# Output bias and causal mask of the maxima: from TensorE matmuls to VectorE adds

## The chip, the cores and the metric

One core of one Trainium2 chip runs the whole program. The metric is device time of one execution, in microseconds (us). The engines are TensorE (PE in the profile, PEld for its weight loads), VectorE (DVE), ScalarE (ACT), GpSimd (POOL) and SyncE (SP), which issues the DMAs. Each has a queue of its own that runs in order; they meet at semaphores.

## What is computed

A transformer block on x of 4 x 1024 x 256, in float32: causal attention with 16 heads of 16 channels, then a feed-forward part with a Hadamard transform.

```python
# attention, on the layer norm of x
scores = einsum('bhqd,bhkd->bhqk', q, k) / sqrt(16)
scores = where(tril, scores, -inf)
out = softmax(scores) @ v
out = out @ Wo.T + bo                       # the output bias
x = x + layernorm(attention)
# feed-forward, on the layer norm of x
hidden = fwht(silu(x @ W1.T) * (x @ W3.T))
x = x + layernorm(hidden @ W2.T)
```

## The kernel before

The 64 heads (4 batches of 16) are worked on in 16 head groups of four, t = 0 to 15. A projection in full precision is three float32r matmuls of high and low halves (`split_products`, L597 to L605). The program is unrolled into bodies t = -1 to 20. A body has 12 steps s, each with two places, and every engine's queue is written out in the same order of steps (`body`, L750 for PE, L898 for ScalarE, L1067 for VectorE, L1204 for GpSimd). What runs in body t:

- the scores of head group t: `scores` (L707), the exponentials on ScalarE (`exps`, L867), the causal mask of the probabilities on GpSimd (`mask`, L1170), and the product with V (`pv`, L722), one step later;
- the row maxima of head group t + 1, one body ahead. There are 24 pieces k for a head group (`piece`, L176), two in each step: a piece is 128 queries by up to 512 keys, for two heads in two neighbouring PSUM banks. PE makes the product (`max_piece`, L686, matmul at L694). 16 of the 24 pieces end in the causal diagonal; for these `mask_piece` (L699) adds a mask of -1e30 to their last 128 columns by a matmul of the bfloat16 identity with `maskB` into the open accumulation, one for each of the two heads (L704). VectorE then takes the maximum (`reduce_piece`, L1036; L1045, or L1042 for two pieces of the first head groups together). Of the 12 pieces of the first six steps 11 have a mask, of the 12 of the last six 5 (pieces 12, 14, 16, 18 and 19);
- the front part (layer norm, Q, K and V) for a token tile of 256 five tiles ahead, in the bodies up to 10;
- the attention output of tile t - 4, in bodies 4 to 19: VectorE multiplies it by the reciprocals (`normalise_o`, L1005) and splits off its low half (`oc_lo`), PE makes the output projection ("attn"), ScalarE copies it from PSUM into `an` (L839 by way of L807), VectorE takes its statistics;
- the feed-forward part of tile t - 5, from body 5 on: 8 blocks "ffn", whose gate goes through a tanh on ScalarE (L848) and two multiplies on VectorE (L1030, L1033), and the down projection (L679).

So bodies 4 to 14 make the maxima of head groups 5 to 15. Bodies 5 to 10 have a front part and a feed-forward part, bodies 11 to 14 only the latter, body 4 only the former. Bodies 16 to 20 have neither scores nor maxima, only the last token tiles.

The bias of the output projection is part of the matmul: a 128 x 128 tile of ones times `bo_r`, whose first row holds the bias (high and low half) and whose other rows are zero, added to each half tile at L657.

PSUM has one bank for the product with V and a ring of seven (`RING`) for all else. `ring_of_banks` (L198) gives every use its bank or pair of banks in the order of use, least recently used first, and PE waits before each use until the former user's reader is done (`wait_for_banks`, L614; for maxima the reader is VectorE's reduction, semaphore `m_red`; for scores the exponentials).

Of the kernel before, what the change touches and what calls it, by code (L numbers as in the profile page):

```python
# [20 lines left out]
F32 = mybir.dt.float32  # L21
# [6 lines left out]
P = 128  # L28
# [202 lines left out]
def block(nc, x, wqT, wkT, wvT, woT, bo, w1T, w3T, w2T, had, ident, upper, out):  # L231
    ctx = ExitStack()
    with ctx:
# [23 lines left out]
        wo = [sb(f"wo_{n}", [P, KC, D], F32R) for n in ("hi", "lo")]  # L257
        bo_r = [sb(f"bo_{n}", [P, D], F32R) for n in ("hi", "lo")]
        ones = sb("ones", [P, P], F32R)
        w13 = [sb(f"w13_{n}", [P, 2, KC, H], F32R) for n in ("hi", "lo")]  # L260
# [37 lines left out]

        hadF, upF, bo_row = On[:, 0, 0:P], On[:, 0, P:2 * P], On[0:1, 1, 0:D]
        raw_wo = raw[:, 1536:2048].rearrange("p (k n) -> p k n", k=KC)  # L300
# [74 lines left out]
        vg_set = sem("vg_set")  # L375
        m_full, m_red = sem("m_full"), sem("m_red")

# [33 lines left out]
        def _(sp):  # L411
# [150 lines left out]
            for dst, src in ((hadF, had), (upF, upper), (raw_wo, woT.rearrange("(k p) n -> p k n", p=P)),  # L562
                             (bo_row, bo.rearrange("(o n) -> o n", o=1))):
                sp.dma_start(dst, src).then_inc(rest_in, 16)
# [31 lines left out]
        def _(pe):  # L596
# [22 lines left out]
            def x_part(kind, j, i, n):  # L619
# [31 lines left out]
                elif kind == "attn":  # L651
                    if i == 0:
                        pe.wait_ge(c_ohi, c + 1)
                        pe.wait_ge(c_olo, c + 1)
                    split_products(half, oT, wo, slice(i * P, (i + 1) * P), slice(0, D), KC, stop=False)
                    for n in range(2):
                        mm = nc.tensor.matmul(half, ones[:], bo_r[n][:], start=False, stop=(n == 1))  # L657
                    done = c_attn
# [27 lines left out]
            def max_piece(t, par, k):  # L686
                p, i, r, k0, w, diag = piece(t, k)
                for part in NEEDS[maxima_shared(t)][k]:
                    pe.wait_ge(stacked[par][part][p], 32 * (t // 2 + 1))
                if not second_of_four(t, k):  # L690
                    wait_for_banks("max", k, t)
                for half in range(2):
                    lo = 64 * half
                    mm = nc.tensor.matmul(max_banks(k, t)[:, half, :], Qs[par][lo:lo + 48, p, i * P:(i + 1) * P],  # L694
                                          Ks[par][lo:lo + 48, p, k0:k0 + w], start=True, stop=not diag)
                    if not diag:
                        mm.then_inc(m_full, 1)

            def mask_piece(t, k):  # L699

                _, _, _, _, w, diag = piece(t, k)
                if diag:
                    for half in range(2):
                        nc.tensor.matmul(max_banks(k, t)[:, half, w - P:w], identB[:], maskB[:],  # L704
                                         start=False, stop=True).then_inc(m_full, 1)
# [84 lines left out]
            def bodies(t, *rest):  # L790
                if t == 4:
                    pe.wait_ge(w2_set, 1)
                    pe.wait_ge(lo_set, 5)
                    pe.wait_ge(w13_set, 3)
# [10 lines left out]
        def _(act):  # L805
# [3 lines left out]
            def x_reader(kind, j, n, reused=True):  # L809
# [22 lines left out]
                elif kind == "maxT":  # L832
                    act.wait_ge(m_T, after(m_T, 2 * u + j + 1))
                    act.wait_ge(mrow_in[j], after(mrow_in[j], 64 * u))
                    copy(mrow[:, j, :], whole[0:32, 0:P]).then_inc(m_row, 1)
                elif kind == "attn":
                    act.wait_ge(c_attn, after(c_attn, c + 1))
                    act.wait_ge(c_x1, after(c_x1, c))
                    copy(an, halves).then_inc(c_raw, 1)  # L839
                elif kind == "ln2T":  # L840
# [45 lines left out]
            def late_weights():  # L886
                act.wait_ge(rest_in, 64)
                act.wait_ge(small_set, 1)
                copy(bo_r[0][0:1, :], bo_row).then_inc(hi_set, 1)
                copy(wo[0][:], raw_wo).then_inc(hi_set, 1)  # L890
# [63 lines left out]
        def _(dve):  # L954
# [56 lines left out]
            def x_reader(kind, j, n):  # L1011
# [48 lines left out]
            def split(n):  # L1060
                dst, src, hi = ((wqk[1][:, :, 0:D], raw_q, wqk[0][:, :, 0:D]), (wqk[1][:, :, D:2 * D], raw_k, wqk[0][:, :, D:2 * D]),
                                (wv[1][:], raw_v, wv[0][:]), (bo_r[1][0:1, :], bo_row, bo_r[0][0:1, :]),
                                (wo[1][:], raw_wo, wo[0][:]))[n]
# [3 lines left out]
            def body(t, par, second, maxima, front, wo_stage, ffn_stage):  # L1067
# [4 lines left out]
                for s in range(NS):  # L1072
                    if (t, s) == (-1, 4):
                        split(3)
                        split(4)
                    m = (2 * s, 2 * s + 1) if maxima else ()
# [49 lines left out]
            nc.vector.memset(mhalf[:], -0.5)  # L1126
            nc.vector.memset(ones[:].bitcast(F32), 1.0)
            for n in range(2):
                nc.vector.memset(bo_r[n][:].bitcast(F32), 0.0)
            nc.vector.memset(spare[:], 0.0).then_inc(small_set, 1)  # L1130
# [158 lines left out]
```

## Time and profile before

| | us |
|---|---|
| median of 3 runs | 932.66 (931.1 to 934.44) |
| the profiled execution | 931.87 |
| its span, first to last instruction | 929.9 |
| busy: PE, VectorE, ScalarE, GpSimd | 868.5, 641.6, 524.1, 317.9 |
| mean granted TensorE clock | 0.986 |

A line of the timeline gives start, duration, engine, source line, operation, output and inputs by their names, how many instructions are merged, and in brackets how long the engine was idle before it and whom it waited for. The start of one line to the start of the next is what an instruction takes in its queue; the duration given is longer for matmuls, since they overlap. A grouped line gives the count, busy time, mean duration in ns, and the idle time of the engine before such instructions.

### The profile page before, as it was taken

The numbers are of one execution on the slowest core, as the hardware profiler recorded it, in microseconds if no ns is written. First come the engines' busy times: TensorE is split into PE (matmuls) and PEld (weight loads), VectorE is DVE, ScalarE is ACT, GpSimd is POOL, SyncE is SP. The second block draws the span as 40 slices with busy tenths as digits, with TensorE's granted clock in tenths as the row PEclk, the third lists the DMA queues.
The fourth block names the chain that finished last, engine by engine and source line by source line (L and its number), as shares of the span: only waits on it lengthen the run. The fifth ranks groups of instructions, "written<-read, shape, count | busy, mean of one in ns | idle before, by whom it ended". The sixth has DMA issues, their size and how long they took to land.

```text
span 929.9 us, 18845 instructions
## 1 busy us (share of the span) xinstructions
PE 868.5 (93%) x6928; PEld 587.5 (63%) x6928; DVE 641.6 (69%) x1306; ACT 524.1 (56%) x909; POOL 317.9 (34%) x533
## 2 busy tenths in 40 slices
PE   4988899899999999999999999999999999998996
PEld 4745445344476676667666676657565656688996
DVE  6767876868876777767677776776777684366553
ACT  3334665665656565656557565656566575744443
POOL 1217422322332323234242323333333434344444
PEclk9988999999999999999999999999999999999998
DMA  4656264243423232322324232122121212121100
GB/s 144 206 174 230 63 217 142 76 135 101 131 79 121 82 126 82 110 77 63 121 86 133 71 109 85 56 67 73 55 75 55 86 55 70 44 64 48 47 13 23
DMA packets 79308, 88.20 MB, mean 95 GB/s; under 512 B 12785, under 2 KB 61554, under 8 KB 79218
## 3 DMA queue, kind: packets, MB, share of 16 engines
q1 hardware_dynamic: 79218, 87.00, 29.7%
q8 instruction: 56, 0.92, 0.4%
q14 instruction: 34, 0.28, 0.1%
HBM read 48.43 MB, written 38.01 MB: 93 GB/s over the span
## 4 chain that ended last, share of the span: by engine, by line
PE 66%; DVE 13%; ACT 10%; issue 5%; POOL 3%; DMA 2%; SPq 1%; POOLq 0%; DVEq 0%; ACTq 0%
PE Rp L602 23%; PE Vp L735 12%; PE Rp L717 10%; PE Rp L679 8%; PE Rp L694 8%; DVE m L1045 6%; ACT Pt L878 6%; PE Rp L704 4%; ACT work L863 1%; DVE st L961 1%; POOL hh_lo L1188 1%; DVE work L1033 1%; DVE hw L1030 1%; POOL rs L1160 1%; DVE work L973 1%
## 5 line engine op out<-in xcount | busy, mean ns | idle before, releaser
L1045 DVE TENSOR_REDUCE m<-Rp 128x2 f32<-128x1024 f32 (+3 forms) x344 | 338.8, 1000 | 89.7 <-PE Rp L694 59.9
L878 ACT ACTIVATE Pt<-Rp 128x1024 f32<-128x1024 f32 (+2 forms) x352 | 292.0, 838 | 99.8 <-PE Rp L717 94.8
L717 PE MATMUL Rp<-Qs,Ks 50*128 50x512 f32 (+3 forms) x768 | 167.0, 439 | 6.2 <-DVE m L1045 3.2
L735 PE MATMUL Vp<-Pt,Vg 128*32 128x512 f32 (+3 forms) x1536 | 167.6, 501 | 3.0 <-POOL Pt L1176 2.5
L694 PE MATMUL Rp<-Ks,Qs 48*128 48x512 f32 (+3 forms) x768 | 146.4, 377 | 22.5 <-DVE m L1045 9.7
L717 PEld LDWEIGHTS Rp<-Qs,Ks 50*128 50x128 f32 x768 | 71.2, 185 | 146.0 <-issue 83.1
L1188 POOL TENSOR_TENSOR hh_lo<-work,hh_hi 128x256 fp32r<-128x256 f32 x128 | 93.3, 738 | 87.2 <-ACT hh_hi L807 87.0
L1030 DVE SCALAR_TENSOR_TENSOR hw<-work,Rp 128x256 f32<-128x256 f32 x128 | 53.7, 420 | 90.7 <-ACT work L848 79.6
L1173 POOL TENSOR_TENSOR spare_p<-spare_p 1x1 f32<-1x1 f32 x128 | 23.7, 185 | 258.3 <-ACT Pt L878 233.7
L602 PE MATMUL Rp<-nT_hi,w_hi 128*128 128x256 f32 x512 | 108.8, 294 | 0.0
L694 PEld LDWEIGHTS Rp<-Ks,Qs 48*128 48x128 f32 x768 | 75.1, 188 | 49.7 <-ACT Pt L878 22.3
L602 PE MATMUL Rp<-nT_lo,w_hi 128*128 128x256 f32 x512 | 101.2, 279 | 0.0
L602 PE MATMUL Rp<-nT_hi,w_lo 128*128 128x256 f32 x512 | 100.6, 278 | 0.0
L1160 POOL TENSOR_TENSOR rs<-ve,mhalf 128x2 f32<-128x2 f32 x64 | 44.5, 695 | 157.7 <-DVE ve L969 157.6
L848 ACT ACTIVATE work<-Rp 128x256 f32<-128x256 f32 x128 | 48.4, 378 | 69.0 <-PE Rp L602 69.0
L1176 POOL TENSOR_SCALAR_AFFINE_SELECT Pt<-Pt 128x512 f32<-128x512 f32 x128 | 80.4, 628 | 0.0
L602 PEld LDWEIGHTS Rp<-nT_hi,w_hi 128*128 128x128 f32 x512 | 77.7, 190 | 1.8 <-issue 1.2
L679 PE MATMUL Rp<-w_hi,hh_hi 128*128 128x256 f32 x256 | 74.7, 292 | 3.9 <-POOL hh_lo L1188 3.9
L602 PEld LDWEIGHTS Rp<-nT_hi,w_lo 128*128 128x128 f32 x512 | 78.0, 188 | 0.0
L602 PEld LDWEIGHTS Rp<-nT_lo,w_hi 128*128 128x128 f32 x512 | 77.9, 188 | 0.0
L807 ACT ACTIVATE work<-Rp 128x256 f32<-128x256 f32 (+2 forms) x50 | 23.9, 477 | 88.3 <-PE Rp L679 71.1
L704 PE MATMUL Rp<-maskB,identB 128*128 128x128 bf16 x512 | 73.6, 226 | 0.0
(117 smaller groups left out, 1296.9 us busy)
## 6 DMA issues: line engine op xcount, KB each, us to landing
Qs<-qk_scratch SPq DMA_DIRECT2D x136, 96.0 KB, 2.2
Ks<-qk_scratch SPq DMA_DIRECT2D x136, 96.0 KB, 2.2
o_scratch<-On SPq DMA_DIRECT2D x32, 256.0 KB, 2.4
qk_scratch<-qk_hi SPq DMA_DIRECT2D x28, 256.0 KB, 3.2
qk_scratch<-qk_hi SPq DMA_DIRECT2D x12, 512.0 KB, 2.8
qk_scratch<-qk_lo SPq DMA_DIRECT2D x24, 256.0 KB, 3.2
work<-in_x SPq DMA_DIRECT2D x21, 256.0 KB, 2.9
work<-o_scratch SPq DMA_DIRECT2D x32, 128.0 KB
```

The lines of the kernel that those rows point to most:

```text
L602: mm = nc.tensor.matmul(dst, left[lh][:, k, lcols], right[rh][:, k, rcols], start=(n == 0), stop=stop and n == 3 * k_chunks - 1)
L679: mm = nc.tensor.matmul(half, hh[lh][:, k, j * P:(j + 1) * P], w2[rh][:, k, :], start=(k == 0 and m == 0), stop=(k == NF - 1 and m == 2))
L694: mm = nc.tensor.matmul(max_banks(k, t)[:, half, :], Qs[par][lo:lo + 48, p, i * P:(i + 1) * P], Ks[par][lo:lo + 48, p, k0:k0 + w], start=T ...
L704: nc.tensor.matmul(max_banks(k, t)[:, half, w - P:w], identB[:], maskB[:], start=False, stop=True).then_inc(m_full, 1)
L717: mm = nc.tensor.matmul(pair("score", 2 * s + p, t)[:, half, at:at + n], Ks[par][lo:lo + 50, pp, kb * P:(kb + 1) * P], Qs[par][lo:lo + 50, ...
L735: mm = nc.tensor.matmul(Vp[32 * h:32 * h + 32, CH - n:CH], Vg[par][:, kb, h, :], Pt[:, s % 2, h, 0:n], start=(kb == 0), stop=(kb == 4 * c ...
L878: nc.scalar.activation(Pt[:, s % 2, 2 * p:2 * p + 2, 0:n], pair("score", 2 * s + p, t)[:, :, 0:n], ACT.Exp, scale=SCALE).then_inc(exp_done, 1)
L1030: nc.vector.scalar_tensor_tensor(hw[:, j % 2, :], th[:, j % 2, :], 1.0, whole[:, 0:QT], ALU.add, ALU.mult)\
L1045: nc.vector.tensor_reduce(dst[:, 2 * p:2 * p + 2], pair("max", k, t)[:, :, 0:w], AX.X, ALU.max, negate=True)\
L1160: nc.gpsimd.tensor_tensor(rs[:, n, :], ve[:, n, :], mhalf[:], ALU.pow).then_inc(s_rs, 1)
L1176: nc.gpsimd.affine_select(out=v, in_=v, compare_op=ALU.is_ge, fill=0.0, base=0, pattern=[[0, HG], [1, P]], channel_multiplier=-1).then_inc ...
L1188: nc.gpsimd.tensor_tensor(hh[1][:, j, :], hf[:, j % 2, :], hh[0][:, j, :].bitcast(F32), ALU.subtract)\
```

## The change

The bias of the output projection is no longer a matmul. It is loaded once, broadcast to all 128 partitions, and VectorE adds it while it reads the projection out of PSUM into `an`, which ScalarE did by a copy. The tile of ones, `bo_r`, the split of the bias and their memsets are gone.

For head groups t >= 5 the mask of the maxima is no longer a matmul. PE signals a piece as full after its product; VectorE adds `maskB` to the last 128 columns of both heads in place, in PSUM, waits for the end of that add (`m_msk`), and then reduces. Head groups 0 to 4 stay as they are.

```diff
+def vector_masks(t, k):
+    return t >= 5 and piece(t, k)[5]
+
+def masked_ahead(t, k):
+    return sum(vector_masks(u, j) for u in range(t + 1) for j in range(NM if u < t else k + 1))
...
-        bo_r = [sb(f"bo_{n}", [P, D], F32R) for n in ("hi", "lo")]
-        ones = sb("ones", [P, P], F32R)
+        bias = sb("bias", [P, D])
...
-                             (bo_row, bo.rearrange("(o n) -> o n", o=1))):
+                             (bias[:], bo.rearrange("(o n) -> o n", o=1).to_broadcast([P, D]))):
                 sp.dma_start(dst, src).then_inc(rest_in, 16)
...
-                    split_products(half, oT, wo, slice(i * P, (i + 1) * P), slice(0, D), KC, stop=False)
-                    for n in range(2):
-                        mm = nc.tensor.matmul(half, ones[:], bo_r[n][:], start=False, stop=(n == 1))
+                    mm = split_products(half, oT, wo, slice(i * P, (i + 1) * P), slice(0, D), KC)
                     done = c_attn
...
                     mm = nc.tensor.matmul(max_banks(k, t)[:, half, :], Qs[par][lo:lo + 48, p, i * P:(i + 1) * P],
-                                          Ks[par][lo:lo + 48, p, k0:k0 + w], start=True, stop=not diag)
-                    if not diag:
+                                          Ks[par][lo:lo + 48, p, k0:k0 + w], start=True, stop=not diag or vector_masks(t, k))
+                    if not diag or vector_masks(t, k):
                         mm.then_inc(m_full, 1)
...
-                if diag:
+                if diag and not vector_masks(t, k):
...
-                elif kind == "attn":
-                    act.wait_ge(c_attn, after(c_attn, c + 1))
-                    act.wait_ge(c_x1, after(c_x1, c))
-                    copy(an, halves).then_inc(c_raw, 1)
...
-                copy(bo_r[0][0:1, :], bo_row).then_inc(hi_set, 1)
...
+                elif kind == "attn":
+                    dve.wait_ge(c_attn, after(c_attn, c + 1))
+                    dve.wait_ge(c_x1, after(c_x1, c))
+                    nc.vector.tensor_tensor(an, halves, bias[:].rearrange("p (o d) -> p o d", o=1).to_broadcast([P, 2, D]), ALU.add)\
+                      .then_inc(c_raw, 1)
...
                 dve.wait_ge(m_full, 2 * NM * t + 2 * k + 2)
+                if vector_masks(t, k):
+                    block = max_banks(k, t)[:, :, w - P:w]
+                    nc.vector.tensor_tensor(block, block, maskB[:].rearrange("p (o q) -> p o q", o=1).to_broadcast([P, 2, P]), ALU.add)\
+                      .then_inc(m_msk, 1)
+                    dve.wait_ge(m_msk, masked_ahead(t, k))
...
-            nc.vector.memset(ones[:].bitcast(F32), 1.0)
-            for n in range(2):
-                nc.vector.memset(bo_r[n][:].bitcast(F32), 0.0)
```

## Rows read from the trace of the kernel before

**Rows 1.** The page: the chain that ended last, share of the span by engine.

```profile
PE 66%; DVE 13%; ACT 10%; issue 5%; POOL 3%; DMA 2%; SPq 1%; POOLq 0%; DVEq 0%; ACTq 0%
```

**Rows 2.** Stretches of bodies 4, 9, 13: length; PE, PEld, DVE, ACT, POOL busy; clock; DMA.

```profile
215.97:255.84 39.87, 37.23 (x292) 19.59 (x288) 33.07 (x60) 26.11 (x38) 12.34 (x22) 1.00 0.41 127
...
470.15:523.87 53.72, 52.90 (x437) 35.99 (x434) 38.60 (x83) 32.13 (x57) 17.71 (x31) 1.00 0.31 96
...
677.14:726.97 49.83, 48.12 (x396) 31.38 (x393) 35.71 (x72) 29.74 (x53) 17.00 (x30) 1.00 0.22 66
```

**Rows 3.** Grouped by line and shape, PE: mask and bias (bo_lo has as many).

```profile
L704 PE MATMUL Rp<-maskB,identB 128*128 128x128 bf16 x512 | 73.6, 226 | 0.0
...
L657 PE MATMUL Rp<-bo_hi,ones 128*128 128x256 f32 x32 | 9.3, 290 | 0.0
```

**Rows 4.** Timeline of PE, bodies 9, 13 and 4: starts with and without masks.

```profile
498.38 0.40 PE L694 MATMUL Rp<-Ks,Qs 48*128 48x512 f32 x2
...
499.12 0.40 PE L602 MATMUL Rp<-nT_lo,w_hi 128*128 128x256 f32 x2
...
715.79 0.39 PE L694 MATMUL Rp<-Ks,Qs 48*128 48x512 f32 x2
...
716.34 0.28 PE L679 MATMUL Rp<-w_lo,hh_hi 128*128 128x256 f32 x1
716.46 0.28 PE L679 MATMUL Rp<-w_hi,hh_lo 128*128 128x256 f32 x1
...
248.21 0.28 PE L704 MATMUL Rp<-maskB,identB 128*128 128x128 bf16 x2
248.42 1.07 PE L735 MATMUL Vp<-Pt,Vg 128*32 128x512 f32 x8
```

**Rows 5.** Grouped by line and shape, VectorE: 256 columns; 512 from PSUM; 512 from SBUF.

```profile
L1033 DVE TENSOR_TENSOR work<-hw,Rp 128x256 f32<-128x256 f32 x128 | 53.8, 421 | 4.4
...
L956 DVE TENSOR_TENSOR nT_lo<-Rp,nT_hi 128x512 fp32r<-128x512 f32 x18 | 11.9, 661 | 0.8 <-ACT nT_hi L807 0.8
...
L956 DVE TENSOR_TENSOR oT_lo<-work,oT_hi 128x512 fp32r<-128x512 f32 x16 | 10.9, 683 | 0.3
```

**Rows 6.** Timeline of VectorE, body 9 (reductions of pieces 1, 3, 5, 11).

```profile
473.07 0.42 DVE L1030 SCALAR_TENSOR_TENSOR hw<-work,Rp 128x256 f32<-128x256 f32 x1 [1.19 <-ACT work L848]
473.53 0.42 DVE L1033 TENSOR_TENSOR work<-hw,Rp 128x256 f32<-128x256 f32 x1
473.87 0.69 DVE L1045 TENSOR_REDUCE m<-Rp 128x2 f32<-128x512 f32 x1
...
477.46 1.22 DVE L1045 TENSOR_REDUCE m<-Rp 128x2 f32<-128x1024 f32 x1
...
482.17 0.42 DVE L1030 SCALAR_TENSOR_TENSOR hw<-work,Rp 128x256 f32<-128x256 f32 x1 [1.43 <-ACT work L848]
...
482.97 0.69 DVE L1045 TENSOR_REDUCE m<-Rp 128x2 f32<-128x512 f32 x1
...
496.99 1.23 DVE L1045 TENSOR_REDUCE m<-Rp 128x2 f32<-128x1024 f32 x1 [1.64 <-PE Rp L694]
```

**Rows 7.** Timeline of PE, body 9: pieces 4 and 6 of the maxima.

```profile
479.84 0.23 PE L694 MATMUL Rp<-Ks,Qs 48*128 48x128 f32 x2
...
483.80 0.44 PE L694 MATMUL Rp<-Ks,Qs 48*128 48x384 f32 x2
```

**Rows 8.** Timeline of VectorE, body 13: output multiply, gate, reduction of piece 9.

```profile
692.90 1.29 DVE L1005 TENSOR_TENSOR work<-work,oT_hi 128x512 f32<-128x512 f32 x1
...
695.16 0.42 DVE L1030 SCALAR_TENSOR_TENSOR hw<-work,Rp 128x256 f32<-128x256 f32 x1 [0.34 <-ACT work L848]
...
695.96 0.69 DVE L1045 TENSOR_REDUCE m<-Rp 128x2 f32<-128x512 f32 x1
```

**Rows 9.** Timeline of PE, body 13: piece 10 of the maxima.

```profile
697.17 0.33 PE L694 MATMUL Rp<-Ks,Qs 48*128 48x384 f32 x2
```

**Rows 10.** Timeline of VectorE, the first of the four last tiles: the shift of the feed-forward norm.

```profile
844.07 0.16 DVE L991 SCALAR_TENSOR_TENSOR nmr<-mv,rs 128x2 f32<-128x2 f32 x1 [0.81 <-POOL rs L1160]
```

More of the change, by code:

```diff
@@ L297, in block @@
         raw_q, raw_k, raw_v = (raw[:, i * 512:(i + 1) * 512].rearrange("p (k n) -> p k n", k=KC) for i in range(3))
-        hadF, upF, bo_row = On[:, 0, 0:P], On[:, 0, P:2 * P], On[0:1, 1, 0:D]
+        hadF, upF = On[:, 0, 0:P], On[:, 0, P:2 * P]
         raw_wo = raw[:, 1536:2048].rearrange("p (k n) -> p k n", k=KC)
@@ L375, in block @@
         vg_set = sem("vg_set")
-        m_full, m_red = sem("m_full"), sem("m_red")
+        m_full, m_msk, m_red = sem("m_full"), sem("m_msk"), sem("m_red")
         m_all, m_hi, m_cat, m_T, m_row = (sem(n) for n in ("m_all", "m_hi", "m_cat", "m_T", "m_row"))
@@ L792, in bodies @@
                     pe.wait_ge(w2_set, 1)
-                    pe.wait_ge(lo_set, 5)
+                    pe.wait_ge(lo_set, 4)
                     pe.wait_ge(w13_set, 3)
@@ L1061, in split @@
                 dst, src, hi = ((wqk[1][:, :, 0:D], raw_q, wqk[0][:, :, 0:D]), (wqk[1][:, :, D:2 * D], raw_k, wqk[0][:, :, D:2 * D]),
-                                (wv[1][:], raw_v, wv[0][:]), (bo_r[1][0:1, :], bo_row, bo_r[0][0:1, :]),
+                                (wv[1][:], raw_v, wv[0][:]),
                                 (wo[1][:], raw_wo, wo[0][:]))[n]
@@ L1074, in body @@
                         split(3)
-                        split(4)
                     m = (2 * s, 2 * s + 1) if maxima else ()
```

## The prediction

> **What bounds the kernel now.** I read the chain of waits first: TensorE (PE) holds 66% of the time to the end, VectorE (DVE) 13%, ScalarE (ACT) 10% [rows 1]. Then I cut the span into bodies, from the first score matmul of one to that of the next. The masks of head groups five to fifteen are made one body ahead, so they lie in bodies 4 to 14: body 4 is 39.87 us, bodies 5 to 10 some 53.7 each (body 9 stands for them), bodies 11 to 14 some 49.8 each (body 13 stands for them) [rows 2]. PE is busy in 52.9 of 53.7 us, 48.1 of 49.8 and 37.2 of 39.9; DVE in 38.6, 35.7 and 33.1 [rows 2]. So DVE seems to have 15, 14 and 7 us free per body. But both queues run in order and share seven PSUM banks: PE may start a piece only when DVE has reduced the piece that held its banks. The question is where DVE's free time lies relative to those hand-overs.
>
> The profiled execution took 931.87 us, its span 929.9; the median of the three runs is 0.8 above it. I sum against 931.87 and add 0.8. About 0.3%, 2.8 us, is what a measurement of this kernel can tell from no change.
>
> **What is removed from PE.** The mask matmuls: 32 in each of the 11 bodies, 352 of the 512 [rows 3]. Their mean of 226 ns is latency; what counts is how starts move. A masked 512-wide piece followed by a projection goes from its own start to the third matmul behind it in 0.74 us (498.38 to 499.12), an unmasked one in 0.67 (715.79 to 716.46) [rows 4]: 0.07, call it 0.08 a piece. Where PV or a score follows, the pair holds the queue for its full 0.21 (248.21 to 248.42) [rows 4]. Counting what follows each of the 16 pieces: body 4 has 4 of the cheap sort and 12 of the dear, 2.8 us; a body like 9 has 14 and 2, 1.5 us; one like 13 has 9 and 7, 2.2 us. Over all bodies 2.8 + 6 x 1.5 + 4 x 2.2 = 20.6 us at most. The bias: 4 matmuls a token tile, 64 in all [rows 3]. Matmuls of 256 columns start 0.12 apart (716.34 to 716.46) [rows 4], so 0.47 a tile. In bodies 4 to 15 that is at most 12 x 0.47 = 5.6. In the four last tiles it is worth nothing: there VectorE waits 0.81 us for GpSimd before its shift at 844.07 [rows 10], and the statistics of the projection stand behind that shift in its queue; a projection that is 0.47 earlier, and an add of 0.66 [rows 5] that ends in that same wait, leave them where they are.
>
> **What is added to DVE.** 176 masks, 128x256 from PSUM back to PSUM, each with a wait for its own end before the reduction behind it. No row shows VectorE writing PSUM. The nearest is the multiply of the gate, 128x256 from PSUM to SBUF, 421 ns [rows 5]. It also shows the wait: the first multiply, behind which DVE waits for its own semaphore, is followed after 0.46 us (473.07 to 473.53), the second, without such a wait, after 0.34 (473.53 to 473.87) [rows 6]. So 0.34 is the low end, 0.46 my value since it is the same pattern in shape and wait, and the high end is 0.70, as if another 256 columns had to pass, by the 0.24 between 256 and 512 columns (0.661 against 0.421) [rows 5]. A cost below 0.34 is excluded: no 256-wide row of VectorE is shorter than these two. 16 x 0.46 = 7.4 us a body. The bias add is a 128x512 op, 0.6 to 0.7 [rows 5], one a tile; in bodies 4 to 15 it falls in the idle time that DVE has before the unmasked piece 11, 1.64 us before 496.99 [rows 6], while PE is on the last projection matmuls. ScalarE loses its copy. At the start the removed memsets, the bias split and a broadcast of 128 KB instead of 1 KB lie beside other loads: nothing, give or take 0.5.
>
> The Trainium skill says, in "VectorE: DVE Perf Modes", section "The DRAIN you can't avoid", that a semaphore between VectorE ops costs nothing, as the pipeline empties anyway. The rows above differ, 0.12 a wait; by the page the mask would be 0.34 and the result rival 3.
>
> **Body 4.** DVE busy 33.1 + 7.4 + 0.6 = 41.1, already over the 39.9 of the body [rows 2]. So no idle time of DVE would be left, yet it must wait where PE comes later itself (its pieces wait for banks that DVE frees late). Adding 0.46 at each of the 16 masks down its queue and taking off each gap that survives, I get PE out 1.7 us later: +1.7. The least it could be is 41.1 - 39.9 = 1.2.
>
> **A body like 9.** From 473.07 DVE has hardly a gap until piece 4; three masks lie there (pieces 1 to 3), 1.38, less one gap of 0.2: the reduction of piece 3, from 477.46, would end at 479.87 instead of 478.68. PE needs its banks for piece 4, at 479.84 [rows 6, 7]: PE is 0.13 late there, where it would have been 0.3 early. Idle time of 1.43 before 482.17 then absorbs the lag [rows 6], but piece 6 at 483.80 starts 0.14 after the end of the reduction of piece 5 (482.97 and 0.69), so the mask of piece 5 falls on PE whole: 0.44 late [rows 6, 7]. Pieces 6 to 10 give back 0.08 each, less 0.2 for a late lower half of the attention output, the bias gives 0.47: PE is 0.1 early at piece 11. Behind it only five pieces are masked, DVE has long gaps, and four of them gain: 0.4 early at the end. 6 x -0.4 = -2.4.
>
> **A body like 13.** Here DVE is dense around the attention output's multiply: that takes 1.29 at 692.90, and the one gap from there to piece 10 is 0.34, before 695.16 [rows 8]. Masks 6 to 9 add 1.84 less 0.45 of gaps, so the reduction of piece 9 ends 1.4 later, and PE, which had 0.5 to spare behind it (695.96 and 0.69), starts piece 10 at 697.17 about 1.0 late [rows 8, 9]. The bias gives 0.47 back, and behind it the masks of pieces 12 to 19 cost DVE about what they save PE: 0.8 late at the end. 4 x +0.8 = +3.2.
>
> **Sum.** +1.7 - 2.4 + 3.2, and -0.4 for the bias of body 15: +2.1. 931.87 + 2.1 + 0.8 = 934.8. The 26 us that PE is freed of are eaten by the hand-overs.
>
> **Rivals.** 1. Writing PSUM is dear, and VectorE binds. Each further 0.1 a mask comes through at the hand-overs: 3 or 4 masks before the tight one, so 0.3 x 6 + 0.4 x 4, and all 16 in body 4: 5 us per 0.1. At 0.6 to 0.70 it is +9 to +14: 944 in the middle. It decides from a mask of about 0.5. Against it: reading PSUM costs nothing visible, 0.661 for 512 columns from PSUM against 0.683 from SBUF [rows 5].
> 2. The cover holds: the reductions keep enough distance and PE keeps its gain but for the stretches at a body's start, where ScalarE is late, and body 4. Then -1.6 x 6 - 2.2 x 4 + 1.2 - 0.4 = -17.6 if whole; half of it is 925. For it: 14 to 15 us of free DVE. Against it: the 0.14 before piece 6.
> 3. The own wait is free: 0.34 a mask, 0.12 less, -6: 929.
> A lower granted clock of an idler PE gets no chance: it is 1.00 in all these bodies, also in the one where PE is least busy [rows 2].
>
> **How the numbers follow.** The forecast 0.52 (930 to 939: same 0.33, slower 0.16, faster 0.03); rival 1 0.23, slower; rival 2 0.12, faster; rival 3 0.13, faster. Faster 0.28, same 0.33, slower 0.39. The cases lie on both sides; the likeliest one's own range is 930 to 939. For 8 in 10 I go from 923, which leaves out the larger half of rival 2, to 946, which leaves out the dear end of rival 1.
>
> **What would show it.** A mask group of 176 at some 430 ns, its reduction 0.46 behind; 160 PE mask matmuls left; DVE 76 to 80 us busier; body 4 at 41.6, bodies 5 to 10 at 53.3, 11 to 14 at 50.6; more PE idle before pieces and scores put down to the reductions. Wrong would be: bodies 11 to 14 shorter than 49.8 (the cover holds), or bodies 5 to 10 over 54 (the write is dear). The shift at 844.07 or the statistics behind it moving earlier, relative to the down projection, would break the step of the last tiles.

## The result, and the profile after

| | before | changed |
|---|---|---|
| median, 8 runs each | 933.58 us (931.1 to 937.1) | 940.33 us (937.67 to 951.75) |
| ratio, 95% interval | | 1.0063 [1.0045, 1.0082] |
| the profiled execution | 931.87 | 942.84 |
| its span | 929.9 | 940.7 |
| busy: PE, VectorE | 868.5, 641.6 | 851.2, 735.5 |
| mean granted TensorE clock | 0.986 | 0.975 |

Slower, by 0.6%. One of the eight runs of the changed kernel, 951.75, fell in a slower state of the chip; the median has it and the ratio leaves it out. TensorE is 17 us less busy and VectorE 94 us more. A second set of runs of the same kernel, "again", gave 940.37 and 1.0075 [1.005, 1.01]; its profile, with a body 4 of 45.1 us and the same fall of the clock as described below, is the first one over again.

The page of the changed kernel, the chain that ended last by engine: VectorE's share went from 13% [rows 1] to 21%.

```profile
PE 58%; DVE 21%; ACT 8%; issue 7%; POOL 3%; DMA 2%; SPq 1%; POOLq 0%; DVEq 0%; ACTq 0%
```

The same three bodies as in [rows 2] (length; PE, PEld, DVE, ACT, POOL busy; clock; DMA), changed kernel. Body 4 is 5.2 us longer and its clock is 0.85; bodies 9 and 13 are 0.4 and 0.5 longer at a full clock, with 1.8 and 2.3 us less work on PE.

```profile
217.29:262.40 45.11, 38.74 (x258) 19.95 (x254) 40.01 (x77) 25.54 (x37) 12.43 (x22) 0.85 0.36 112
479.12:533.25 54.13, 51.11 (x400) 34.45 (x396) 46.75 (x100) 31.57 (x56) 18.02 (x31) 1.00 0.30 94
687.92:738.22 50.30, 45.83 (x361) 29.82 (x358) 43.90 (x89) 29.18 (x52) 17.18 (x30) 1.00 0.22 65
```

Groups by line and shape, changed kernel: the mask add, the bias add, and what is left of PE's masks.

```profile
L1048 DVE TENSOR_TENSOR Rp<-Rp,maskB 128x256 f32<-128x256 f32 x176 | 74.9, 425 | 9.0 <-PE Rp L701 8.8
...
L1027 DVE TENSOR_TENSOR work<-Rp,bias 128x512 f32<-128x512 f32 x16 | 10.9, 684 | 2.9 <-PE Rp L611 2.9
...
L711 PE MATMUL Rp<-maskB,identB 128*128 128x128 bf16 x160 | 24.3, 237 | 0.0
```

The waits of PE (what waits, for whom: us in total, times, longest), before and then changed. L694 and L701 are the matmuls of the maxima, L717 and L724 those of the scores, L602 and L611 the projections. VectorE's reductions (L1045, then L1057) held PE for 12.9 us before; now for 31.6, and for the first time in front of a projection (L611). A wait is put down there to what came last by the profile, and that can be the wrong one of two: one case is shown further down.

```profile
PE Rp L694 <- DVE m L1045: 9.7, 19, 0.8
PE Rp L694 <- ACT Pt L878: 7.6, 23, 0.6
...
PE Rp L717 <- DVE m L1045: 3.2, 9, 0.7
```

```profile
PE Rp L701 <- ACT Pt L881: 14.3, 34, 0.8
PE Rp L701 <- DVE m L1057: 13.2, 23, 1.1
PE Rp L724 <- DVE m L1057: 12.0, 21, 1.1
...
PE Rp L611 <- DVE m L1057: 6.4, 11, 1.0
```

The rest is told by the lengths of the bodies, first score matmul to first score matmul, read from each kernel's trace. "Rest" is all behind the start of body 15. Ratios are to the kernel before in the same set of runs; its median there was 933.22 for again, bias_only, masks_from_6 and late_half, 932.0 for no_masks, both_masks, keep_2 and keep_5, 933.25 for both_5, keep_0 and late_three. So medians of different sets are compared by their ratios.

| kernel | median us | ratio [95%] | body 3 | body 4 | mean 5-10 | mean 11-14 | rest |
|---|---|---|---|---|---|---|---|
| before | 933.58 | | 36.0 | 39.9 | 53.60 | 49.83 | 153.1 |
| changed | 940.33 | 1.0063 [1.0045, 1.0082] | 37.5 | 45.1 | 54.17 | 50.27 | 152.2 |
| again | 940.37 | 1.0075 [1.005, 1.01] | 37.5 | 45.1 | 54.13 | 50.35 | 152.4 |
| bias_only | 927.19 | 0.993 [0.9909, 0.9952] | 36.1 | 39.4 | 53.08 | 49.09 | 152.8 |
| no_masks | 915.33 | 0.9816 [0.9796, 0.9836] | 37.5 | 40.3 | 52.29 | 48.11 | 151.5 |
| both_masks | 947.62 | 1.0174 [1.0147, 1.02] | 36.0 | 42.1 | 54.88 | 51.20 | 151.7 |
| masks_from_6 | 935.84 | 1.0038 [1.0019, 1.0057] | 37.5 | 40.7 | 54.13 | 50.28 | 151.2 |
| both_5 | 943.51 | 1.0123 [1.0077, 1.0168] | 36.0 | 42.1 | 54.13 | 50.23 | 153.9 |
| keep_0 | 938.92 | 1.0067 [1.0047, 1.0088] | 36.0 | 42.5 | 54.07 | 50.19 | 153.4 |
| keep_2 | 938.75 | 1.007 [1.0045, 1.0095] | 37.5 | 41.5 | 53.71 | 50.43 | 153.8 |
| keep_5 | 939.02 | 1.0073 [1.0047, 1.01] | 36.0 | 44.1 | 53.72 | 50.40 | 153.5 |
| late_half | 926.68 | 0.9927 [0.9903, 0.9952] | 37.5 | 41.9 | 53.02 | 49.37 | 152.4 |
| late_three | 924.1 | 0.9908 [0.988, 0.9935] | 36.0 | 39.4 | 52.95 | 49.09 | 151.1 |

The span grew by 10.9 us: 5.2 in body 4, 6 x 0.58 = 3.5 in bodies 5 to 10, 4 x 0.44 = 1.8 in bodies 11 to 14, 1.5 in body 3, with 0.2 less ahead of body 3 and 0.9 less in the rest. Nothing is changed in body 3; its 1.5 us go with a fall of the clock, of which more below. It stands at 36.0 or 37.5 in the kernels of the table without regard to their edits. The rest is no clean gain either: beside the fall of the clock at its very end, which all have, the profile of the kernel before has one of 3.4 us from 819 us on, and those of the changed kernel have not. The profiles with that fall (before, bias_only, both_5, keep_0, keep_2, keep_5) have a rest of 152.8 to 153.9, the seven without it one of 151.1 to 152.4.

### The profile page after: what moved, and what is told of

It reads as the page before. It is cut to its first block, busy times and chain, and to the rows that moved or that the text cites. A ratio compares the mean times of both kernels' runs of the same rounds, so it can differ in the third digit from the quotient of the medians.

```text
span 940.7 us, 18184 instructions
## 1 busy us (share of the span) xinstructions
PE 851.2 (90%) x6512; PEld 568.6 (60%) x6512; DVE 735.5 (78%) x1494; ACT 515.3 (55%) x892; POOL 321.3 (34%) x533
## 4 chain that ended last, share of the span: by engine, by line
PE 58%; DVE 21%; ACT 8%; issue 7%; POOL 3%; DMA 2%; SPq 1%; POOLq 0%; DVEq 0%; ACTq 0%
PE Rp L611 21%; PE Vp L742 11%; PE Rp L686 9%; PE Rp L724 8%; DVE m L1057 8%; PE Rp L701 7%; ACT Pt L881 4%; DVE Rp L1048 2%; DVE st L963 2%; DVE work L1040 2%; DVE hw L1037 2%; ACT work L866 1%; POOL hh_lo L1196 1%; DVE work L975 1%; PE Rp L711 1%
## 5 line engine op out<-in xcount | busy, mean ns | idle before, releaser
L1057 DVE TENSOR_REDUCE m<-Rp 128x2 f32<-128x1024 f32 (+3 forms) x344 | 341.3, 1003 | 45.4 <-PE Rp L701 24.6
L701 PE MATMUL Rp<-Ks,Qs 48*128 48x512 f32 (+3 forms) x768 | 151.4, 390 | 34.4 <-ACT Pt L881 14.3
L724 PE MATMUL Rp<-Qs,Ks 50*128 50x512 f32 (+3 forms) x768 | 166.2, 437 | 14.1 <-DVE m L1057 12.0
L742 PE MATMUL Vp<-Pt,Vg 128*32 128x512 f32 (+3 forms) x1536 | 172.2, 513 | 3.1 <-POOL Pt L1184 2.5
L724 PEld LDWEIGHTS Rp<-Qs,Ks 50*128 50x128 f32 x768 | 72.0, 187 | 157.3 <-issue 81.1
L1196 POOL TENSOR_TENSOR hh_lo<-work,hh_hi 128x256 fp32r<-128x256 f32 x128 | 96.6, 764 | 83.4 <-ACT hh_hi L814 83.1
L701 PEld LDWEIGHTS Rp<-Ks,Qs 48*128 48x128 f32 x768 | 77.0, 192 | 67.8 <-ACT Pt L881 29.5
L611 PE MATMUL Rp<-nT_hi,w_hi 128*128 128x256 f32 x512 | 110.4, 297 | 6.4 <-DVE m L1057 6.4
L611 PE MATMUL Rp<-nT_lo,w_hi 128*128 128x256 f32 x512 | 101.1, 279 | 0.0
L611 PE MATMUL Rp<-nT_hi,w_lo 128*128 128x256 f32 x512 | 100.7, 278 | 0.0
L611 PEld LDWEIGHTS Rp<-nT_hi,w_hi 128*128 128x128 f32 x512 | 77.1, 188 | 23.6 <-DVE m L1057 10.4
L1048 DVE TENSOR_TENSOR Rp<-Rp,maskB 128x256 f32<-128x256 f32 x176 | 74.9, 425 | 9.0 <-PE Rp L701 8.8
L611 PEld LDWEIGHTS Rp<-nT_lo,w_hi 128*128 128x128 f32 x512 | 77.9, 188 | 0.0
L611 PEld LDWEIGHTS Rp<-nT_hi,w_lo 128*128 128x128 f32 x512 | 77.9, 188 | 0.0
L686 PE MATMUL Rp<-w_lo,hh_hi 128*128 128x256 f32 x256 | 71.3, 279 | 0.0
```

Of the source, the lines that this page charges most:

```text
L611: mm = nc.tensor.matmul(dst, left[lh][:, k, lcols], right[rh][:, k, rcols], start=(n == 0), stop=stop and n == 3 * k_chunks - 1)
L686: mm = nc.tensor.matmul(half, hh[lh][:, k, j * P:(j + 1) * P], w2[rh][:, k, :], start=(k == 0 and m == 0), stop=(k == NF - 1 and m == 2))
L724: mm = nc.tensor.matmul(pair("score", 2 * s + p, t)[:, half, at:at + n], Ks[par][lo:lo + 50, pp, kb * P:(kb + 1) * P], Qs[par][lo:lo + 50, ...
L742: mm = nc.tensor.matmul(Vp[32 * h:32 * h + 32, CH - n:CH], Vg[par][:, kb, h, :], Pt[:, s % 2, h, 0:n], start=(kb == 0), stop=(kb == 4 * c ...
L1048: nc.vector.tensor_tensor(block, block, maskB[:].rearrange("p (o q) -> p o q", o=1).to_broadcast([P, 2, P]), ALU.add)\
L1057: nc.vector.tensor_reduce(dst[:, 2 * p:2 * p + 2], pair("max", k, t)[:, :, 0:w], AX.X, ALU.max, negate=True)\
```

## The experiments

All edits are against the changed kernel.

**The two halves of the change, and the repeat.** bias_only leaves every mask on PE:

```diff
 def vector_masks(t, k):
-    return t >= 5 and piece(t, k)[5]
+    return False
```

> Only the bias is moved to VectorE; all masks stay matmuls. Theory A: 12 token tiles gain up to 0.47 us each, the last four nothing: 3 to 6 us faster than before, 928 to 931. Rival (the add is in VectorE's way, or the 128 KB broadcast at the start delays the first loads): no change or 1 to 3 us slower.

> The changed kernel itself, once more, for a second profile. In its first one TensorE's granted clock fell to half between 220 and 234 us (0.54, 0.50, 0.50 in three windows of 4 us), inside body 4, which took 45.1 us instead of 39.9. Theory A (hand-overs): the fall is by chance; without it body 4 is 42 to 43 us long, the other bodies stay as they were (54.2 on the mean for 5 to 10, 50.3 for 11 to 14), and the time is 938 to 941. Theory B (clock): the denser waiting of TensorE in body 4 brings the low clock each time; then body 4 is again near 45 us and its clock again near 0.85.

Measured: the bias alone is a gain, 927.19, 6.0 us under the 933.22 of its set and a little more than the 3 to 6 expected, and its bodies are shorter by 0.5 in all of 4 to 10 and by 0.74 in 11 to 14. The masks then cost 940.37 - 927.19 = 13.2 us. In again the fall of the clock in body 4 came back, as theory B had it, with a time of 940.37 that theory A had as well. In the first of the last four tiles VectorE's timeline shows the step that the prediction gave nothing (bias_only):

```profile
835.16 0.69 DVE L1027 TENSOR_TENSOR work<-Rp,bias 128x512 f32<-128x512 f32 x1
836.06 0.16 DVE L993 SCALAR_TENSOR_TENSOR nmr<-mv,rs 128x2 f32<-128x2 f32 x1 [0.21 <-POOL rs L1168]
```

The add sits in the wait for GpSimd, which shrinks from 0.81 [rows 10] to 0.21, and the shift behind it comes no earlier for it: it starts 2.79 us behind the last matmul of the down projection in both kernels (841.28 to 844.07, 833.27 to 836.06).

**What PE saves and what VectorE costs.** no_masks takes VectorE's adds away and leaves PE's off too; the mask is thus missing from the maxima of head groups 5 to 15. both_masks gives PE its masks back and keeps VectorE's adds.

```diff
 # no_masks, reduce_piece
-                if vector_masks(t, k):
-                    block = max_banks(k, t)[:, :, w - P:w]
-                    nc.vector.tensor_tensor(block, block, maskB[:].rearrange("p (o q) -> p o q", o=1).to_broadcast([P, 2, P]), ALU.add)\
-                      .then_inc(m_msk, 1)
-                    dve.wait_ge(m_msk, masked_ahead(t, k))
 # both_masks, max_piece
-                                          Ks[par][lo:lo + 48, p, k0:k0 + w], start=True, stop=not diag or vector_masks(t, k))
-                    if not diag or vector_masks(t, k):
+                                          Ks[par][lo:lo + 48, p, k0:k0 + w], start=True, stop=not diag)
+                    if not diag:
                         mm.then_inc(m_full, 1)
-                if diag and not vector_masks(t, k):
+                if diag:
```

> The change, but the causal masks of the maxima of head groups five to fifteen are left out on both engines (the maxima then run over later keys too). It prices the removal alone. Forecast's sum: PE gains 20.6 us at most on the masks; with the bias, bodies 5 to 10 at 51.5 to 52, 11 to 14 at 47.5, body 4 at 38 or less, the time 910 to 916. Rival (most mask matmuls lie beside waits for the exponentials and gain nothing): within 5 us of the bias alone, 922 to 927.

> The change, but the mask matmuls are kept as well, so that diagonal blocks are masked twice (-2e30, the same maxima). It prices VectorE's adds alone, against the bias alone. Hand-over theory: bodies 5 to 10 at 54.5 to 55.5, 11 to 14 at 51 to 52, that is 1.5 to 2.5 us a body above the bias alone; the time 945 to 952. Clock theory: with the mask matmuls back in body 4 PE is denser there and the fall of the clock at 220 us goes away or shrinks to one step of 3.4 us. Rival (the adds are hidden and it is the late start of the reductions' inputs that costs): near the changed kernel, 938 to 942.

The four kernels make a square. With PE's masks, VectorE's adds cost 1.0174 - 0.993 = 0.0244 of 933, 23 us; without them, the changed kernel over no_masks, 23 to 24. Taking PE's masks away gains 0.993 - 0.9816 = 0.0114, 11 us, without VectorE's adds, and 9 to 10 with them. The prediction had 20.6 "at most" for the gain. A body of 5 to 10 gets 53.08 - 52.29 = 0.8 of the 1.5, one of 11 to 14 gets 1.0 of the 2.2. Much of what PE saves it spends waiting, for the exponentials above all. Waits of PE, bias_only and then no_masks:

```profile
PE Rp L701 <- ACT Pt L881: 7.5, 23, 0.6
```

```profile
PE Rp L701 <- ACT Pt L881: 16.2, 36, 0.8
```

Both times lie in the ranges expected (915.33 in 910 to 916, 947.62 in 945 to 952), though the bodies of no_masks came out longer than expected, 52.29 against 51.5 to 52 and 48.11 against 47.5, and its body 4 has a fall of the clock.

**Body 4.** masks_from_6 starts VectorE's masks one head group later, both_5 gives PE the masks of head group 5 back beside VectorE's.

```diff
 # masks_from_6
-    return t >= 5 and piece(t, k)[5]
+    return t >= 6 and piece(t, k)[5]
 # both_5, max_piece
-                                          Ks[par][lo:lo + 48, p, k0:k0 + w], start=True, stop=not diag or vector_masks(t, k))
+                                          Ks[par][lo:lo + 48, p, k0:k0 + w], start=True, stop=not diag or t > 5 and vector_masks(t, k))
-                    if not diag or vector_masks(t, k):
+                    if not diag or t > 5 and vector_masks(t, k):
                         mm.then_inc(m_full, 1)
-                if diag and not vector_masks(t, k):
+                if diag and not (t > 5 and vector_masks(t, k)):
```

> The change, but masks on VectorE only from head group six on, so that body 4 keeps its mask matmuls. Theory A: body 4 goes back to 39.5 us, the rest as in the changed kernel; the time is 3 to 5 us below the changed kernel, 935 to 938. Rival (the loss is in the ten later bodies): within 1 us of the changed kernel.

> The changed kernel, but head group five (body 4) has its mask matmuls as well as VectorE's adds. So far every kernel without mask matmuls in body 4 had a fall of the granted clock there, of 3.4 to 13.7 us, and of the four with them only one did, of 3.4. Clock theory: with TensorE denser the fall shrinks to 3.4 us or nothing, body 4 is 42 to 43 us though TensorE has more work than in the changed kernel, and the time is 1 to 3 us lower. Hand-over theory alone: body 4 is as long as in the changed kernel or 0.5 longer, 45 to 45.6, the fall stays.

Measured: without VectorE's masks in body 4 the kernel is 4.5 us faster in the medians (935.84), 2.3 to 3.5 by the ratios, though the forecast gave this body +1.7. Its body 4 is 40.7 us, not the 39.5 expected, with a fall of the clock of 3.4 us in it. both_5 asks whether the rest is the clock. Stretches of the changed kernel around the start of body 4 (217.29) show the granted clock at 0.54, 0.50 and 0.50, the lower of its two levels (1.2 GHz), though PE is busy in nearly all of the time then:

```profile
212.00:220.00 8.00, 6.15 (x60) 2.65 (x52) 7.57 (x14) 4.19 (x6) 2.31 (x7) 1.00 0.24 71
220.00:224.00 4.00, 3.70 (x16) 1.20 (x16) 3.85 (x11) 1.68 (x3) 2.18 (x5) 0.54 0.71 218
224.00:228.00 4.00, 3.90 (x21) 2.02 (x20) 3.49 (x8) 1.79 (x3) 0.77 (x2) 0.50 0.25 70
228.00:232.00 4.00, 3.96 (x20) 2.89 (x17) 2.95 (x5) 0.77 (x2) 1.32 (x3) 0.50 0.30 90
232.00:236.00 4.00, 3.23 (x23) 1.71 (x21) 2.77 (x7) 2.04 (x4) 0.00 (x0) 0.75 0.03 11
```

Body 4 of both_5, with the same adds on VectorE and PE's matmuls put back, keeps the upper level. Its first 3.11 us, up to where the clock of the changed kernel falls, and the same stretch of the changed kernel: PE is busy for 2.69 us there and for 2.09 here.

```profile
215.81:257.94 42.13, 36.86 (x290) 19.01 (x286) 39.66 (x77) 25.71 (x37) 12.42 (x22) 1.00 0.38 121
...
215.81:218.92 3.11, 2.69 (x22) 1.36 (x18) 2.91 (x8) 2.86 (x4) 0.43 (x2) 1.00 0.57 172
```

```profile
217.29:220.40 3.11, 2.09 (x16) 0.99 (x12) 2.97 (x8) 2.97 (x4) 0.42 (x2) 0.99 0.58 167
```

42.1 us against 45.1, with 13.7 us at the lower level. Over all profiles: of the seven executions in which body 4 lacks all or some of PE's masks (changed, again, no_masks, late_half, keep_2, keep_5, keep_0) seven have a fall in it, of the six with all of them one (masks_from_6). That does not make the missing masks the cause. In late_half the fall starts 3.2 us into body 4, where its PE still has every mask; the first one it lacks is that of piece 12. Six executions have a fall in body 3 as well, which no edit touches (the ones with 37.5 in the table), and all six of them, masks_from_6 among them, have the one in body 4. Without a fall in body 3, keep_5 and keep_0 have one in body 4, and before, bias_only, both_masks, both_5 and late_three have none.

With PE's masks in place and no fall, VectorE's adds make body 4 42.1 us, +2.3 (both_5 and both_masks). What the changed kernel's own body 4 would be without a fall no run shows; PE has less to do in it, so +2.3 is an upper estimate. keep_2, with a short fall of 3.4 us and the mask of piece 2 back on PE, has +1.6, keep_0, with one of 3.4 us at its very end, +2.6.

The timed executions say what the falls are worth there. The expectation that both_5 would be 1 to 3 us faster missed: it has 943.51, at a ratio of 1.0123 [1.0077, 1.0168]. But its four runs had a mean granted clock of 0.977 over the whole program, the 13 of changed and again behind the ratios 0.982, the 40 of the kernel before in the later sets 0.984. Within the 40 a run takes 4.7 us more for each 0.01 of clock that it has less, within the 13 3.7 us more. As an estimate from that, the lower clock makes up under 1 us of the changed kernel's loss and some 2 to 2.5 of the distance of both_5; at one clock of 0.984 the fitted lines give 932.7 before, 939.4 changed and 940.4 for both_5. Where in the program those runs lost their clock is not known. The terms without any fall come to about the same: at most 2.3 + 3.5 + 1.8 - 0.3 (body 15, from bias_only) = +7.3, against medians that differ by 6.8 and 7.2. So nearly all of the loss is one of hand-overs, and the 3 us of clock in body 4 are a feature of the two profiles more than of the timed runs.

**Which hand-over binds.** Each of keep_2, keep_5 and keep_0 gives one masked piece of each head group back to PE.

```diff
 # keep_2 (keep_5 and keep_0 likewise)
-    return t >= 5 and piece(t, k)[5]
+    return t >= 5 and k != 2 and piece(t, k)[5]
```

> The change, but piece 2 of the maxima keeps its mask matmul. New theory: in bodies 5 to 10 block 2 of the feed-forward matmuls takes the banks of piece 2 and started 0.3 us behind its reduction before, 0.05 behind it after; so this one mask costs TensorE 0.46 there, and bodies 5 to 10 get 0.4 to 0.5 us shorter each, in bodies 11 to 14 (where piece 3 follows the reduction of piece 2 by 0.05) 0.2 to 0.4: 3 to 4.5 us in all below the changed kernel. Rival (the lag only adds up, whichever piece it comes from): the same as an average mask, 13 us / 16 = 0.8 us.

> The change, but piece 5 of the maxima keeps its mask matmul. Forecast's step: in bodies 5 to 10 this mask falls on TensorE whole, as piece 6 starts 0.14 us behind the reduction of piece 5: 0.3 to 0.45 us a body shorter in bodies 5 to 10 than in the changed kernel, about 0 in bodies 11 to 14 (piece 7 and the scores there have over 1 us of room): 2 to 2.5 us in all. Rival as in keep_2: 0.8 us in all.

> The change, but piece 0 keeps its mask matmul. In nine bodies of the changed kernel the subtraction that ends the maxima of the body (128x16, two sources in SBUF) takes 1.25 us instead of 0.17, while GpSimd's 1.27 us add runs. Without the mask of piece 0 it comes 0.46 earlier. If it is the overlap, its duration goes back to 0.17 in all or nearly all bodies. Theory A: this cost nothing, as VectorE waits for the first gate block behind it anyway: bodies 5 to 14 as in the changed kernel within 0.1 us. Rival: the 1.1 us a body come off TensorE's path, 0.5 to 1 us a body, 5 to 9 in all.

The prediction had named piece 6, behind the reduction of piece 5, and nothing at piece 2. First the traces of body 9. Before, VectorE and then PE: the reduction of piece 2 ends at 476.56, and the second feed-forward block, which takes the banks of piece 2, starts at 476.86, right behind the mask of piece 3.

```profile
475.61 0.95 DVE L1045 TENSOR_REDUCE m<-Rp 128x2 f32<-128x768 f32 x1
```

```profile
476.43 0.40 PE L694 MATMUL Rp<-Ks,Qs 48*128 48x512 f32 x2
476.76 0.29 PE L704 MATMUL Rp<-maskB,identB 128*128 128x128 bf16 x2
476.86 0.48 PE L602 MATMUL Rp<-nT_hi,w_hi 128*128 128x256 f32 x2
```

The changed kernel, VectorE and then PE: two masks and their waits lie ahead, the reduction ends at 486.55, and PE stands for 0.83 us until 486.61.

```profile
482.92 0.43 DVE L1048 TENSOR_TENSOR Rp<-Rp,maskB 128x256 f32<-128x256 f32 x1
483.38 0.69 DVE L1057 TENSOR_REDUCE m<-Rp 128x2 f32<-128x512 f32 x1
...
485.13 0.42 DVE L1048 TENSOR_TENSOR Rp<-Rp,maskB 128x256 f32<-128x256 f32 x1
485.59 0.96 DVE L1057 TENSOR_REDUCE m<-Rp 128x2 f32<-128x768 f32 x1
...
492.69 0.42 DVE L1048 TENSOR_TENSOR Rp<-Rp,maskB 128x256 f32<-128x256 f32 x1
493.15 0.69 DVE L1057 TENSOR_REDUCE m<-Rp 128x2 f32<-128x512 f32 x1
```

```profile
485.38 0.40 PE L701 MATMUL Rp<-Ks,Qs 48*128 48x512 f32 x2
486.61 0.51 PE L611 MATMUL Rp<-nT_hi,w_hi 128*128 128x256 f32 x2 [0.83 <-DVE m L1057]
...
493.99 0.44 PE L701 MATMUL Rp<-Ks,Qs 48*128 48x384 f32 x2 [0.49 <-ACT Pt L881]
```

In its body the reduction of piece 2 is 1.02 us later (two masks of 0.46, and a lag of 0.10 from before them, of which more in the last section), the room behind it shrank from 0.30 to 0.06, and the projection is at 7.48 us into the body instead of 6.71: 0.77 late. Piece 6, at 493.99, is at 14.87 instead of 13.65, 1.22 late: the reduction of piece 5 ahead of it (493.15 and 0.69) ends 0.15 earlier, as it did by 0.14 before [rows 6, 7], so the mask of piece 5 came on top. The bracket of that line names ScalarE. Piece 6 waits for two readers, the exponentials of score 5 and the reduction of piece 5; the former were done at 492.66,

```profile
492.07 0.59 ACT L881 ACTIVATE Pt<-Rp 128x512 f32<-128x512 f32 x1
```

so it is the reduction that held it. In keep_5 piece 6 has no wait and stands 0.48 earlier in its body. The other bodies of 5 to 10 are 0.74 to 1.29 late at piece 6; body 7, with the 0.74, has no wait there.

In keep_2 the same projection waits only 0.27:

```profile
479.45 0.40 PE L701 MATMUL Rp<-Ks,Qs 48*128 48x512 f32 x2
480.12 0.51 PE L611 MATMUL Rp<-nT_hi,w_hi 128*128 128x256 f32 x2 [0.27 <-DVE m L1057]
```

and bodies 5 to 10 are 0.45 shorter (54.15, the mean of the two sets, to 53.71). keep_5 gains 0.43 there as well, keep_0 at most 0.1 (54.07). An average mask, the rival, would have given 0.8 us in all, 0.13 a body. So in the traces two hand-overs bind in a row, the one that was named and one that was not. The times do not show it: the ratios 1.007, 1.0073 and 1.0067 of the three lie between the two of the changed kernel, 1.0063 and 1.0075, where keep_2 was expected 3 to 4.5 us lower and keep_5 2 to 2.5. The intervals are some 4 to 5 us wide, and the 2.7 us of the traces would be hard to see in them.

In bodies 11 to 14 none of the three gains: 50.43, 50.40 and 50.19 against 50.3. For keep_2 a gain of 0.2 to 0.4 was expected there; that missed. The wait that counts there comes later, at score 19, which takes the banks of piece 17. Body 13 before, and changed:

```profile
713.42 0.44 PE L717 MATMUL Rp<-Qs,Ks 50*128 50x384 f32 x2
```

```profile
725.21 0.45 PE L724 MATMUL Rp<-Qs,Ks 50*128 50x384 f32 x2 [1.10 <-DVE m L1057]
```

**Only the late pieces.** If the masks of the first six steps do the harm, those of the last six might pay.

```diff
 # late_half
+    return t >= 5 and k >= 12 and piece(t, k)[5]
 # late_three
+    return 6 <= t <= 11 and k in (12, 14, 16) and piece(t, k)[5]
```

> The change, but VectorE masks only the five diagonal pieces of a body's second half (pieces 12, 14, 16, 18, 19) from head group five on; the eleven of the first half stay matmuls. Theory A: in a body's second half VectorE has long gaps, so these five masks are hidden and TensorE gains on them; bodies 5 to 10 come out near 52.8, 11 to 14 near 49, the time 6 to 10 us below before: 924 to 928. Rival (a mask costs wherever it stands, about 1 us more than TensorE gains for 16, so 0.3 for 5): no faster than the bias alone.

> A version to beat both: the bias on VectorE, and VectorE masks only pieces 12, 14 and 16, only in the bodies 5 to 10, where VectorE has long gaps behind them and no bank is handed over close behind. Against the bias alone TensorE saves 3 x 0.1 a body: bodies 5 to 10 at 52.8 to 52.9 instead of 53.1, 1 to 2 us in all, 925 to 927. Rival: as with the five late pieces, the gain goes at the next hand-over and it equals the bias alone.

late_half, 926.68, can't be told from bias_only, 927.19: bodies 5 to 10 gain 0.06 each, bodies 11 to 14 lose 0.28. The latter was expected as a gain. The loss is at score 19 again, which waits there as in the changed kernel (body 13 of late_half):

```profile
713.25 0.45 PE L724 MATMUL Rp<-Qs,Ks 50*128 50x384 f32 x2 [1.11 <-DVE m L1057]
```

So VectorE's late masks cost there too. late_three, without them in bodies 11 to 14, waits 0.1 at this place, as bias_only does. Bodies 6 and 8 have such a place of their own: there piece 13 takes the banks of piece 12 and waits for its reduction, in the changed kernel, late_half and late_three, and not before or in bias_only (body 6 of late_three):

```profile
338.38 0.50 PE L701 MATMUL Rp<-Ks,Qs 48*128 48x512 f32 x2 [0.19 <-DVE m L1057]
```

That is why bodies 6 and 8 of the changed kernel, 54.6 to 54.8, are longer than bodies 5 and 7, 53.6 to 53.8: by score 14 they have lost another 0.4 and 0.6. late_three keeps three masks of bodies 5 to 10 alone: 924.1, 0.9908 [0.988, 0.9935], the fastest kernel that computes the reference. It is faster than the kernel before and the changed one, but its lead over bias_only (0.993 [0.9909, 0.9952]) is within the intervals, and its bodies 5 to 10 differ by 0.13 each, 0.8 us in all. What can be called shown is the bias.

## Why the prediction was right or wrong

Forecast was 934.8, measured 940.33. The kernel is slower by 0.6%, the sign that had the largest chance; the likeliest case, +2.1 us, was itself still within 0.3%, and its own range of 930 to 939 is passed by 1.3. The range of 923 to 946 holds the time, but not by its reasons: it went up to 946 for a dear mask add, and the add cost what was taken. The mechanism was the one of the forecast, PE held at the hand-overs; but the term of bodies 5 to 10 was too low by 5.9 us, that of bodies 11 to 14 too high by 1.4, and the clock was left out.

- **The mask on VectorE:** 0.46 taken. Measured 425 ns busy and, from the add at 482.92 to its reduction at 483.38, 0.46, which is the mean of all 176 too. Right. Rival 1, the dear write to PSUM, falls with it: its point was a mask of 0.5. The sign named for it, bodies 5 to 10 over 54, did show (54.17), from another cause. Rival 3 falls too, as its point was a mask of 0.34. That the wait for the own end makes the 0.12 is read from these spacings; no run leaves the wait out. The rule of the Trainium skill, "VectorE: DVE Perf Modes", section "The DRAIN you can't avoid", by which it would be 0.34, isn't borne out by the rows at this place.
- **VectorE 76 to 80 us busier:** 94. 74.9 us of masks and 10.9 of bias are 86. The other 8 are as much as the subtractions of the last section grew by (7.9 us to 15.9), beside GpSimd's instructions; smaller changes up and down cancel.
- **Rival 2, the cover holds:** no. Bodies 5 to 14 became longer by 0.03 to 1.1 us each, with PE waiting 31.6 us for reductions in place of 12.9. (Half of its 17.6 us off 932.7 would be 923.9, not the 925 written; nothing hangs on it.)
- **Bias:** 5.6 at most, slightly too low. bias_only gained 6.0 in the median; its profile shows 0.5 in each of bodies 4 to 10, and 0.74 in bodies 11 to 14, where the 0.47 was a little low. The step of the last four tiles held: the wait for GpSimd took the add in.
- **PE's gain of 20.6 at most:** a bound, and it served as one. 11 us could be had.
- **Body 4, +1.7:** +5.2 in the two profiles of the changed kernel, with a clock of 0.85; +2.3 or less without a fall of the clock (both_5 and both_masks, as told above), so that the walk down VectorE's queue may have been nearly right. In both_5 and keep_0 PE lost most at score 5 (+0.88 and +0.89) and score 21 (+1.06 and +1.28, counted from 0 like the pieces), the uses of banks that reductions free; the prediction had walked along the pieces. The sentence that a lower clock "gets no chance" failed: it rested on a clock of 1.00 in the body before [rows 2], where PE was busy in 37.2 of 39.9 us; the changed body has 38.7 of 45.1.
- **Bodies 5 to 10, -0.4 each:** wrong in sign, +0.58 each, 5.9 us in the sum. The step that failed is "PE is 0.13 late there": the walk down VectorE's queue looked at piece 4 and piece 6 and passed over the second feed-forward block, whose banks are those of piece 2. There PE had 0.30 us to spare, and two masks ahead of it. It came out 0.77 late, and the 0.44 of piece 5 then fell on that in full. This is the step that cost the forecast its number. From there on the forecast's slope is the measured one: in body 9 from 1.22 late at piece 6 to 0.41 at the end, 0.81 won back; forecast was 0.84, from 0.44 late to 0.4 early.
- **Bodies 11 to 14, +0.8 each:** +0.44. Forecast was piece 10 about 1.0 late; it is 0.5 late (697.17 is 20.03 into its body, 708.46 is 20.54). The reduction of piece 9, forecast 1.4 later, is 0.85 later. That difference is about what the multiply of the attention output became shorter by, which the dense stretch was built on: 1.29 us at 692.90 [rows 8], and now

```profile
704.64 0.68 DVE L1007 TENSOR_TENSOR work<-work,oT_hi 128x512 f32<-128x512 f32 x1
```

0.61 less. The masks ahead of it push it past a GpSimd instruction that it used to meet (last section). In keep_0, keep_2 and both_5 it is 0.68 too, in bias_only 1.29 in each of bodies 11 to 14. Behind piece 10 the forecast let the masks cost VectorE about what they save PE; in fact score 19, which waits for the reduction of piece 17, falls back by 0.78, alike in the changed kernel, keep_0 and keep_2, and the end is 0.47 late. That the late masks cost PE nothing was the second step that failed; it was hidden by the first part of the body being less late than forecast.

## What to carry to other kernels

Work that moves from the engine that bounds a kernel to one with free time must be checked at every hand-over of a shared buffer, those to other users of the ring included, and not only at the pair of instructions that the edit touches: here 15 us of free VectorE time in a body of 54 did not hold 7.4 us of masks, since one room of 0.3 us lay behind two of them and one of 0.14 behind the next. The bias, moved in the same change, is one instruction a tile and lies where VectorE waits anyway; it was worth 6 us, and the change as a whole hid that. Measure the parts of a change alone before judging the sum.

## What was not expected of the hardware

**A VectorE instruction on SBUF stretches while GpSimd runs.** In bodies 6 to 14 of the changed kernel a subtraction of 128x16 takes 1.25 to 1.29 us in place of 0.17. Timeline of the changed kernel, VectorE, and then GpSimd:

```profile
480.97 1.25 DVE L958 TENSOR_TENSOR mcat<-m,mcat 128x16 fp32r<-128x16 f32 x1
482.14 0.41 DVE L1037 SCALAR_TENSOR_TENSOR hw<-work,Rp 128x256 f32<-128x256 f32 x1
```

```profile
480.92 1.27 POOL L1190 TENSOR_TENSOR work<-work,x 128x512 f32<-128x512 f32 x1 [2.24 <-ACT work L866]
```

It ends with GpSimd's add (482.22 and 482.19). Groups by line of the changed kernel and of keep_0, where the reductions ahead of it come earlier and the two no longer meet:

```profile
L958 DVE TENSOR_TENSOR mcat<-m,mcat 128x16 fp32r<-128x16 f32 x32 | 15.9, 497 | 1.1
```

```profile
L958 DVE TENSOR_TENSOR mcat<-m,mcat 128x16 fp32r<-128x16 f32 x32 | 6.1, 190 | 1.1
```

The Trainium skill, "SBUF — State Buffer", section "Who interferes with whom", says that a VectorE instruction with two inputs in SBUF and a GpSimd instruction that reads SBUF exclude each other, whole instruction against whole instruction. The trace agrees, 1.25 against 1.27. The multiply of bodies 11 to 14 is the same case the other way round: two SBUF sources, 1.29 us before the change, beside two GpSimd instructions from 692.37 to 693.64, and 0.68 after it, behind them. The mask add, with one source in PSUM, was never stretched (415 to 433 ns). But two sources are not needed: in both_masks it is the cast into `mcat`, just ahead of the subtraction and with one source, that meets GpSimd's add, in six bodies, and takes 1.28 us where it takes 0.17 in the changed kernel.

```profile
479.75 1.28 POOL L1190 TENSOR_TENSOR work<-work,x 128x512 f32<-128x512 f32 x1 [2.25 <-ACT work L866]
479.78 1.28 DVE L1068 CAST mcat<-m 128x16 fp32r<-128x16 f32 x1
```

The stretched subtraction itself cost little: the gate behind it needs ScalarE's tanh and starts 3.02 us into body 9, in keep_0, which is free of it, at 2.93 after a wait for the tanh. This is the lag of 0.10 met above, and the bodies of keep_0 are shorter by some 0.1.

**The clock fell although PE was busy for most of the time.** In the rows of body 4 above PE is busy in 6.15 of the 8.00 us before the fall, at 1.00, and in 3.70 to 3.96 of each 4.00 at the lower level. masks_from_6 was busier, 6.73 in the 8.00 from 212 us on, and fell too. Body 3, the same code in all kernels, shows 36.0 without and 37.5 with a fall. Why it starts in one execution and not in the next, these runs do not say.
